# Second cross attention: its query weights loaded a stage earlier, parts of the rotary biases made in other places

**Profiler page.** How to read it: one execution, slowest core, us unless ns; L and a number is a source line. 1 busy time by engine, 2 the same in 40 slices (tenths; PEclk the granted TensorE clock), 3 DMA queues, 4 the chain that set the end, 5 groups by cost and what they waited for, 6 DMA issues and landing times. The chain is left out here.

```text
span 2618.9 us, 64377 instructions
## 1 busy us (share of the span) xinstructions
PE 2439.4 (93%) x24513; PEld 1903.6 (73%) x24513; DVE 1696.1 (65%) x3970; ACT 1282.9 (49%) x2972; POOL 1475.7 (56%) x1676
## 2 busy tenths in 40 slices
PE   6898999999999999998797999599999999998997
PEld 3457788888887878786465579478888888886665
DVE  5676868687868677774575844366556655653665
ACT  3565656565656565654342324254455445543443
POOL 6896767575767675764672245565456545332233
PEclk9999999999999999999897999799999999999998
DMA  4232212111111121110002459532234323210001
GB/s 166 113 140 79 61 36 50 34 46 39 41 40 46 34 50 34 46 32 8 30 5 94 142 165 314 185 119 76 67 95 103 75 68 94 71 45 15 3 4 35
DMA packets 223075, 190.04 MB, mean 73 GB/s; under 512 B 88705, under 2 KB 210514, under 8 KB 222770
## 3 DMA queue, kind: packets, MB, share of 16 engines
q1 hardware_dynamic: 206386, 151.19, 19.2%
q0 software_dynamic: 10080, 30.00, 4.5%
q10 hardware_dynamic: 6304, 4.72, 0.6%
HBM read 151.53 MB, written 34.31 MB: 71 GB/s over the span
## 5 line engine op out<-in xcount | busy, mean ns | idle before, releaser
L288 POOL TENSOR_TENSOR rk<-ss,neg_half 128x32 f32<-128x32 f32 x64 | 348.6, 5447 | 247.6 <-DVE ss L270 247.6
L1768 PE MATMUL banks<-rowsT,qk 128*128 128x257 f32 x1024 | 243.1, 380 | 0.9 <-ACT qk L1689 0.9
L321 ACT ACTIVATE ksq<-kT 128x512 f32<-128x512 f32 x256 | 161.1, 630 | 160.3 <-DVE kT L264 160.3
L264 DVE COPY kT<-banks 128x512 f32<-128x512 f32 x256 | 177.0, 692 | 60.7 <-PE banks L375 56.6
L375 PE MATMUL banks<-x_hi,wk_hi 128*128 128x256 f32 x1024 | 213.4, 289 | 1.1 <-DVE kT L264 1.0
L1768 PEld LDWEIGHTS banks<-rowsT,qk 128*128 128x128 f32 x1024 | 189.4, 190 | 27.5 <-ACT qk L1689 1.2
L375 PE MATMUL banks<-x_hi,wk_lo 128*128 128x256 f32 x1024 | 206.8, 284 | 0.0
L375 PE MATMUL banks<-x_lo,wk_hi 128*128 128x256 f32 x1024 | 205.6, 282 | 0.3 <-DVE x_lo L256 0.3
L1222 ACT ACTIVATE score<-score,ntop 128x289 f32<-128x289 f32 x256 | 135.4, 530 | 115.6 <-DVE ntop L1103 115.4
L1577 POOL DMA_INDIRECT parts<-scratch_expert,address x128 | 131.9, 1030 | 93.0 <-DVE residual L1475 45.9
L1606 POOL CAST r_hi<-diff 128x512 fp32r<-128x512 f32 x64 | 41.5, 648 | 249.9 <-PE banks L1794 249.1
(11 more groups left out here) (368 smaller groups left out, 6539.7 us busy)
## 6 DMA issues: line engine op xcount, KB each, us to landing
rowsT<-in_ctxT SPq DMA_DIRECT2D x64, 257.0 KB, 2.8
wgu<-in_expert_gu SPq DMA_DIRECT2D x64, 256.0 KB, 3.9
rows<-in_ctx SPq DMA_DIRECT2D x64, 256.0 KB, 3.2
raw<-in_ctx SPq DMA_DIRECT2D x61, 256.0 KB, 2.7
scratch_qT<-qT SPq DMA_DIRECT2D x16, 512.0 KB, 2.6
scratch_kT<-kT SPq DMA_DIRECT2D x16, 512.0 KB, 3.0
q<-scratch_qT SPq DMA_DIRECT2D x64, 128.0 KB
kT<-scratch_kT SPq DMA_DIRECT2D x64, 128.0 KB
```

Source lines behind the costliest of these rows:

```text
L264: nc.vector.tensor_copy(m.kT[:, k, 2 * i:2 * i + 2, 0:ROWS], banks[i % 2].rearrange("p (a r) -> p a r", a=2)).then_inc(s.kT, 1)
L288: nc.gpsimd.tensor_tensor(m.rk[:], m.ss[:], kit.neg_half[:, 0:KF * H], ALU.pow).then_inc(s.rk, 1)
L321: nc.scalar.activation(m.ksq[:, 2 * i:2 * i + 2, :], m.kT[:, k, 2 * i:2 * i + 2, 0:ROWS], ACT.Square).then_inc(s.ksq, 1)
L1768: mm = nc.tensor.matmul(score[h][:, c - h * HALF, 0:CTX], m.qk[:, f, j, c * BT:(c + 1) * BT, :].rearrange("p h q -> p (h q)"), m.rowsT[:, ...
```

**Old kernel.**

| | before |
|---|---|
| median of 3 runs | 2626.02 us (2624.39 to 2628.48) |
| profiled execution | 2620.7 us, span 2618.9 us |
| TensorE busy | 2439.4 us (93%) |
| VectorE busy | 1696.1 us (65%) |
| ScalarE busy | 1282.9 us (49%) |
| GpSimd busy | 1475.7 us (56%) |
| query weights, DMA | 1024 KB, 5.2 us from issue to landing |

**Task.**

```python
def reference(x, ctx_1024, mask, ...):
    x = x + _L0_xattn_ref(ctx_1024, _layernorm(x), mask, ...)
    x = x + _L0_attn_ref(_layernorm(x), ...)          # plain self attention
    x = x + _L0_ffn_ref(_layernorm(x), ...)           # 64 experts, top 8
    x = x + _L1_xattn_ref(_layernorm(x), ctx_1024, wq, wk, wv, wo, bo)
    x = x + _L1_attn_ref(_layernorm(x), ...)          # causal, rotary, latent 32
    x = x + _L1_ffn_ref(_layernorm(x), ...)
    return x

def _L1_xattn_ref(inputs_q, inputs_kv, wq, wk, wv, wo, bo):
    q = einsum('bsf,fhd->bshd', inputs_q, wq) / sqrt(64)
    k = einsum('bsf,fhd->bshd', inputs_kv, wk)
    v = einsum('bsf,fhd->bshd', inputs_kv, wv)
    attn = softmax(einsum('bqhd,bkhd->bhqk', q, k))
    y = einsum('bhqk,bkhd->bqhd', attn, v)
    return einsum('bqhd,hdo->bqo', y, wo) + bo
```

**Patch.** The weights of the first self attention get memory that outlives their stage (8 KB in each partition). When the 59th of the 64 experts is done, SyncE loads the query weights of the second cross attention into that memory, which has their size; the second cross attention has no such load and no such buffer any more. In its opening, `rest` (VectorE), `mid` (ScalarE) and `low` (VectorE) move from beside `queries(0)` into the second tile's turn, and GpSimd issues one more gather of the second tile (six, not five) before it makes the first tile's inverse root.

```diff
 def cross_plain(...):
-            wq=([P, FC, INNER], F32), parts=...
+            parts=...
...
-                sp.dma_start(m.wq[:], w_q.rearrange("(f p) n -> p f n", p=P)).then_inc(s.w_in, 16)
                 sp.wait_ge(rotary.s.loaded, rotary.count)
...
                     normed_rows(0, i, range(i, i + 1))
                     if i == 0:
                         rotary.biases(dve)
+                    else:
+                        rotary.rest(dve)
                     queries_T(i, 2, range(i, i + 1))
+                    if i == 1:
+                        rotary.low(dve)
                     queries_T(i, 4, range(i, i + 1))
-                rotary.rest(dve)
                 queries(0)
-                rotary.low(dve)
                 maxima(0, 0)
...
                 for c in range(TOPK):
-                    if c == 5:
+                    if c == 6:
                         inverse(0, 0, range(0, 1))
                     gather(1, c)
...
                 for i in ALL:
                     rows_T(i, range(i, i + 1))
+                    if i == 1:
+                        rotary.mid(act)
                     queries_T(i, 1, range(i, i + 1))
                     queries_T(i, 3, range(i, i + 1))
                     if i == 0:
                         rotary.high(act)
-                rotary.mid(act)
                 queries(0)
...
-                pe.wait_ge(s.w_in, 16)
+                pe.wait_ge(plain.queries_in, 16)
 class PlainWeights:
+    def load_queries(self, engine):
+        engine.dma_start(self.queries, self.kit.dram.wq1.rearrange("(f p) n -> p f n", p=P)).then_inc(self.queries_in, 16)
 def experts(kit, kept, weights, plain):
                 for e in range(E_):
                     sp.wait_ge(s.out, e + 1)
+                    if e == E_ - 6:
+                        plain.load_queries(sp)
                     sp.dma_start(d.expert_tiles[e], m.out[:, e % EB, :]).then_inc(stored[e % EB], 16)
```

More of the change, by code:

```diff
@@ L1377, in _, with cross_plain @@
                 groups(pe, group)
-def cross_plain(kit, stage, kept, weights, w_q, norm, turning, after):
+def cross_plain(kit, stage, kept, weights, plain, norm, turning, after):
     nc, d = kit.nc, kit.dram
@@ L1398, in cross_plain @@
             prob=([P, 2, HC, CTX], F32), ntop=([P, 2, HC], F32), mass=([P, 2, HC], F32), rmass=([P, 2, HC], F32),
-            wq=([P, FC, INNER], F32), parts=([P, 2, TOPK, D], F32), rstd=([P, GN], F32), xl=([P, GN, D], F32), xlT=([P, FC, GT], F32))
+            parts=([P, 2, TOPK, D], F32), rstd=([P, GN], F32), xl=([P, GN, D], F32), xlT=([P, FC, GT], F32))
         oT = m.qT
-        s = kit.sems(stage, "w_in diff r_hi r_lo s_ps ntop p rmass normed pT_ps p_hi p_lo mix_ps mix0 mix1 "
+        s = kit.sems(stage, "diff r_hi r_lo s_ps ntop p rmass normed pT_ps p_hi p_lo mix_ps mix0 mix1 "
                      "o_ps o_act o_dve x_ps x_add qk_ps qk_act qk_dve folded summed eps rstd xl biased xlT_ps xlT q_ps q_act q_dve")
@@ L1755, in queries_T @@
                         for f in range(FC):
-                            mm = nc.tensor.matmul(kit.psum(7 - i % 2)[:, pr % 2 * GT + tiles.start * P:pr % 2 * GT + tiles.stop * P], m.wq[:, f, pr * P:(pr + 1) * P],
+                            mm = nc.tensor.matmul(kit.psum(7 - i % 2)[:, pr % 2 * GT + tiles.start * P:pr % 2 * GT + tiles.stop * P], plain.queries[:, f, pr * P:(pr + 1) * P],
                                                   m.xlT[:, f, span(tiles)], start=(f == 0), stop=(f == FC - 1), skip_group_check=True)
@@ L1892, with __init__ @@
     rotary = False
-    def __init__(self, kit, stack):
-        self.kit = kit
-        self.m = kit.buffers(stack, w=([P, FC, 3 * D], F32), wo=([P, FC, D], F32), gain=([P, 2], F32))
+    def __init__(self, kit, stack, later, queries_in):
+        self.kit, self.flat = kit, kit.buffers(later, flat=([P, FC * 4 * D], F32)).flat
+        gain = kit.buffers(stack, gain=([P, 2], F32)).gain
+        cut = FC * 3 * D
+        self.m = named({"w": self.flat[:, 0:cut].rearrange("p (f n) -> p f n", f=FC), "wo": self.flat[:, cut:].rearrange("p (f n) -> p f n", f=FC), "gain": gain})
+        self.queries, self.queries_in = self.flat[:].rearrange("p (f n) -> p f n", f=FC), queries_in
         self.zeroed, self.loaded, self.count = kit.semaphore("plain_zeroed"), kit.semaphore("plain_loaded"), 16 * (4 + 2 * BT)
@@ L2617, in load_one, with mixture @@
         engine.dma_start(self.wd[:, place, :], d.expert_down[e]).then_inc(loaded, 16)
-def mixture(kit, kept, weights, norm):
+def mixture(kit, kept, weights, norm, plain):
     with kit.stage() as st:
@@ L2626, in mixture @@
         route(kit, weights, norm, kept, early)
-        experts(kit, kept, early)
+        experts(kit, kept, early, plain)
 def route(kit, weights, norm, kept, early):
@@ L2986, in _, with experts @@
                         inner(n, 1)
-def experts(kit, kept, weights):
+def experts(kit, kept, weights, plain):
     nc, d = kit.nc, kit.dram
@@ L3119, in build @@
             norms = named({stage: Norm(kit, stage, outer) for stage in ("sa0", "moe", "lq1", "sa1", "map")})
+            queries_in = kit.semaphore("queries_in")
             kept = kit.buffers(outer, token=([CAP, E_], U32), address=([P, NT, TOPK], U32))
             with kit.stage() as st:
-                plain = PlainWeights(kit, st)
+                plain = PlainWeights(kit, st, outer, queries_in)
                 with kit.stage() as inner:
@@ L3130, in build @@
                 self_attention(kit, "sa0", plain, norms.sa0, mix.load, None, norms.moe)
-                mixture(kit, kept, mix, norms.moe)
+                mixture(kit, kept, mix, norms.moe, plain)
             with kit.stage() as st:
@@ L3135, in build @@
                     cross = CrossWeights(kit, inner, "xa1", False)
-                    cross_plain(kit, "xa1", kept, cross, d.wq1, norms.lq1, turning, norms.sa1)
+                    cross_plain(kit, "xa1", kept, cross, plain, norms.lq1, turning, norms.sa1)
                 last = MapWeights(kit, st)
```

**Forecast.** TensorE was taken to bound the kernel almost everywhere (93% busy), but to wait in the second cross attention's opening. Load 2.2, wait 2.3 and clock 1.2 sum to 5.7 us saved: 2620.3 us, 8 in 10 between 2616.0 and 2624.5.

**After the run.** The edit hardly moved the run time (-0.18%).

The changed kernel takes 2620.88 us (median of 21 runs, 2616.39 to 2625.59), the kernel before 2624.97 us beside it (21 runs, 2617.76 to 2630.64). The ratio is 0.9982, 95% interval 0.9975 to 0.9990: 0.18% faster, 4.7 us of 2625 by the ratio, 4.1 us between the medians.

A forecast was written before the change was run, and what follows sets the result against it.

The forecast's parts named there:

- the odds: Chances given for the whole kernel: faster by over 0.2% 0.55, within 0.2% 0.41, slower 0.04.
- The load term: Opening of the second cross attention: without the 1 MB, the last rotary load lands near 1650.5, saving 2.2 us.
- The bound that was given: Start of TensorE in the opening: the load's saving is never more than the 4.3 us between issue and start.
- The wait term: Before ScalarE's first key-side eviction: TensorE's 2.31 us wait for the middle part and its copy goes, surely 2.3 us.
- The claim that the moved casts cost next to nothing: Second tile's queries: ScalarE's first query eviction slips by about 1 us, inside the slack of the other bank.
- The clock term: Behind the key-side gap: 20 matmuls at clock 0.58 cost 1.6 us more, saved if the clock holds; 1.2 us counted.
- The low clock only moves: Part of the strongest no-gain case, 2626.5 us: the low clock shifts elsewhere while ScalarE's issue still bounds the rotary loads.
- the worst case: No gain, 2626.5 us: 1 MB delays the barrier some 3 us, rotary loads stay issue-bound, the low clock only moves.
- What was said not to matter: Opening: the gather ahead of the inverse root gives nothing; VectorE took up the second tile without idle time before.

**Why the prediction held, and which of its steps did not.**

The forecast was 2620.3 us, 5.7 us less, as a sum of 2.2 us for the load, 2.3 us for TensorE's wait behind the casts and 1.2 us for the clock. Measured were 2620.88 us, a ratio of 0.9982 (0.9975 to 0.9990), 4.1 us less between the medians and 4.7 by the ratio (2.6 to 6.6). So the direction and the place held: from the last expert's output to the fourth batch of the loop the traces show 93.7 us before and 90.1 us after. The sum was 1 us or more too large, within the uncertainty, and the odds leaned to a gain above 0.2%, where 0.18% was measured. That the time came within 0.6 us of the forecast is in part luck: the kernel before measured 2624.97 us in 21 runs, 1.05 us less than the 2626.02 us that the forecast started from.

**The main cause** of the measured gain is that the casts no longer stand ahead of ScalarE's first key-side eviction. Before, TensorE filled six banks and sat 2.31 us, while ScalarE first waited 2.37 us for VectorE's `rest` and then made two casts of 1.26 us. After, the 64 products run in one piece. With the clock at 1.00 on both sides the key-side stretch takes 10.6 us with the casts in their old place and 8.0 us with them moved. From the first key-side matmul to the fourth batch of the loop it took 45.3 to 46.2 us in the four kernels with `rest` and the casts in their old place, and 41.9 to 42.8 us in the three with them moved, one of them with the gathers held back (one execution each, no idle products on TensorE): 3.3 us between the means. With four other casts of 1.25 us put in the old place of the changed kernel the wait came back (2.56 us), that stretch took 45.7 us, and the ratio went from 0.9982 to 0.9997.

**The second cause** is the earlier load. With the 1 MB load issued in the opening of the second cross attention TensorE started 15.7, 15.9 and 16.1 us after the last expert's output in three traces (no idle products), with the load in the experts 14.8, 15.0, 14.8 and 14.8 us in four: 1.05 us between the means. Timed alone the load gave 3.9 us by its ratio (0.9985, 0.9976 to 0.9994), with idle products on TensorE 0.07% or 1.8 us. The part above 1.05 us is not settled: in two of the four traces with the early load the rotary products ran at a clock of 0.82 and took 11.6 and 11.7 us, in the other two and the three without at 0.71 to 0.76 and 12.4 us, which would be 0.4 us more on average.

**The load term was mis-sized**: 2.2 us was forecast, the start of TensorE moved by 1.05 us. The step that failed is that the last rotary load would land some 2 us after its issue once the 1 MB was gone, for which no row of the trace before was given. TensorE started 3.3 us after the end of its issue even with the 1 MB and GpSimd's gathers both out of the way, and 3.4 to 3.75 us after it with the gathers; in the last 2 us of those 3.3 the DMA engines moved 9 GB/s and less, so it is not the bytes of other transfers that were waited for. What it is stays open. The Trainium skill, DMA: Bandwidth & Descriptors, section "Anatomy of one DMA — SWDGE (gpsimd) path", puts the fixed cost of a DMA that GpSimd issues at about 2.0 us, most of it completion. The loads here are issued by ScalarE, and their wait is 1.3 us and more above that figure. The bound that was given, 4.3 us from issue to start, could not be used up.

**The wait term held**: 2.3 us forecast, 2.3 to 2.6 us measured, though the forecast named only the casts and not the wait for `rest` ahead of them, which is half of the 4.9 us for which ScalarE was held. The claim that the moved casts cost next to nothing where they are now held too: between two kernels with idle products the second tile's stretch took 7.71 us without and 7.85 us with them at the same clock of 0.78.

**The clock term had an incomplete reason.** It said that the low clock behind the gap (20 matmuls in 3.77 us) came from the gap, so that part of it, 1.2 us, would go with it. In the four traces without the gap the key-side products did run at 1.00. But of the seven traces with it only five show a low clock, 0.86 over the key-side products and 12.2 to 12.4 us; in two, with the same gap of 2.31 us, the clock was 1.00 and the stretch 10.6 us. So the gap alone does not call the low clock. And some of what was won came back later: where the key-side products ran at 1.00, the clock was at 0.62 to 0.64 in the first 9 us of the loop in three kernels out of four without idle products, with the casts moved or not; that batch took 8.9 to 9.1 us in place of 7.8, so 1.1 us and more were given back. In the fourth, with the gathers held, the first batch took 6.3 us and the second 9.2 us, in place of 7.8 and 7.1. Of the 3.3 us between the means above, 2.6 us are path, so some 0.7 us are left to the clock where 1.2 us was counted. "The low clock only moves" had been given as part of the worst case; it came true in part.

**What was said not to matter did not.** The gather that was moved ahead of the inverse root gives nothing: the second tile's sum starts 0.34 or 0.35 us behind the start of the first tile's last query eviction in all eleven traces, whichever order the gathers have. The 1 MB ahead of the last stores costs nothing in most executions: the barrier opens 4.85 to 4.87 us after the last output in all four traces without it and in six of the seven with it, and the DMA share in the 17 us before that output rose from 0.76 to 0.93 with TensorE as busy as before. In the seventh it opened after 5.4 us; whether the 1 MB did that is not shown. The place of the weights in memory shows no effect (1.0001, 0.9990 to 1.0011).

What stays open is the exact split. By ratios the load alone gave 0.15%, the casts with the gather 0.18% and all together 0.18%, each uncertain by some 0.09%; with the casts alone put back 0.13% was left, so they cost 0.05% there. Set against the kernel with all three moves undone (1.0001), and with the two kernels that have the early load and the old casts taken together (0.9986), the casts gave 0.19% without the early load and 0.04% with it, 0.12% in the mean; the load gave 0.15% without the moved casts and nothing with them, 0.08% in the mean. Each mean is uncertain by some 0.06%, as an estimate from the spread of the single runs. Between kernels with idle products the casts gave 0.08% and the load 0.07%. The timed runs alone therefore do not rank the two causes; the paths of 2.6 and 1.05 us in the traces do. They leave 0.5 to 1.1 us of the 4.1 to 4.7 us to the clock, within the uncertainty.

**What to carry to other kernels.**

Look in each opening for short work of an evicting engine that stands between its last input and its first eviction: TensorE runs on until its banks are full and then waits for exactly that work, so moving it into an earlier wait of the same engine gives its length less the buffering (here 4.9 us on ScalarE became 2.3 us on TensorE). Count the wait for that work's own input with it. When a large load leaves a wait (here 1 MB), price what is left by the last small load's own time from issue to use, read at a quiet moment, not by the bytes that are gone. Differences of a few us between two traces need the granted clock of every stretch beside them, and timed runs of each part alone.

**What the runs showed of the hardware.**

The same opening, with the same work, took 71.7 us in one trace and 74.3 us in another, and its stretches followed the granted clock: 11.99 us at 0.83, 13.54 us at 0.65. The Trainium skill, TensorE: Matmul & The Clock Gate, section "Part 1: The HAM clock gate", says that the same kernel can run another number of matmuls at the low clock in each run; these traces agree, in the middle of a kernel (0.83 against 0.65). It puts the loss of the ramp to full clock at under 1% of a typical kernel's span, which agrees (2.6 us are 0.1%), but here that is as much as each part of the change.

Idle products on TensorE in the gaps of the opening, 69 of them, made the kernel faster: 0.9989 (0.9980 to 0.9998) without any of the three moves, and 0.9974 (0.9966 to 0.9983) with all of them, the lowest ratio here. They did not hold the clock everywhere: the rotary products ran at 0.85 in the first of these kernels and at 1.00 in the other two, the first tile's queries at 0.75 to 0.86 in all three.
